# Attention and expert FFN on one core: a new order in TensorE's step, weight splits, routing steps and keep-warm matmuls at other places

### What does this kernel compute?

```python
x = L0_attn_states                                   # (8, 256, 128) f32, 2048 tokens
q, k, v = (tanh(x @ W + b) for W, b in (q, k, v))    # 16 heads of 64
alpha = softmax(causal(q @ k.T / 8)); ctx = alpha @ v
x = layernorm(x + tanh(ctx @ Wo + bo))
aff = x @ centroids.T; assign = argmax(aff); alpha = sigmoid(max(aff))   # 8 experts
h = relu((layernorm(x) * ln_g[e] + ln_b[e]) @ w1[e].T + b1[e])            # e = assign, F = 512
ye = x + h @ w2[e].T + b2[e]
out = layernorm(x + alpha * ye + (1 - alpha) * x)
```

### What does the change do?

Five things move. In TensorE's step the output chunk of pair k - 3 stands before V's unit. The second halves of the q and k weights are split (high part on ScalarE, low part on VectorE) before step 0 instead of at its end, and the output weights are split at the end of step 0 instead of in step 1. In the routing, the variance stands in step 4 at the residual, ahead of the low parts of that step (it was behind them in step 5, but for the last block), the roots in GpSimd's step 4, the layer norm in VectorE's step 4 (it was 7; 6 in the last block), the choice in step 5 (6; 5 in the last block), ranks and slots in step 7 (next block's 0), the scatter one step earlier. Of the 31 matmuls on the identity 8 stay, and 15 come after the table of tiles has been read.

```diff
@@ -60,14 +60,14 @@
                 plan.setdefault(8 * (b - 1) + 1 + h, []).append(("xT", b, h))
             plan.setdefault(8 * (b + 1) + 3 + h, []).append(("attn", b, h))
         plan.setdefault(8 * (b + 1) + 5, []).append(("aff", b, None))
-        plan.setdefault(8 * (b + 1) + (6 if b == blocks - 2 else 8), []).append(("rank", b, None))
+        plan.setdefault(8 * (b + 1) + (6 if b == blocks - 2 else 7), []).append(("rank", b, None))
     return {k: v for k, v in plan.items() if k < 8 * blocks}
 
 
 WORK_BANKS = 2
 WARM_MATMULS = 8
 KEEP_WARM = 6
-KEEP_WARM_ROWS = 31
+KEEP_WARM_ROWS = (8, 15)
 
 
 def attention_moe(nc, x, Wq, bq, Wk, bk, Wv, bv, Wo, bo, cen, ln_g, ln_b, w1, b1, w2, b2, out):
@@ -453,10 +453,10 @@
                     sum_xT(s)
                 if s >= 1 and i == 3:
                     add_attn(s - 1)
-                if s >= 1 and i == (4 if s == BLOCKS - 1 else 5):
+                if s >= 1 and i == 4:
                     root(s - 1)
-                if s >= 2 and 1 <= i <= BLOCK_TILES:
-                    scatter(s - 2, i - 1)
+                if s >= 2 and i < BLOCK_TILES:
+                    scatter(s - 2, i)
             for t in range(BLOCK_TILES):
                 scatter(BLOCKS - 2, t)
             root(BLOCKS - 1)
@@ -536,6 +536,8 @@
             high_weights(2, 0)
             act.wait_ge(small_ready, 1)
             tanh_qk(0)
+            high_weights(0, 1)
+            high_weights(1, 1)
             act.wait_ge(consts_ready, 2)
             for m in value_units(-1):
                 tanh_v(m)
@@ -551,23 +553,20 @@
                 exp_scores(k)
                 if k + 1 < GROUPS:
                     tanh_qk(k + 1)
-                if k == 1:
-                    act.wait_ge(wout_loaded, 16)
-                    act.copy(w_hi[3][:], stage[:, 3 * HD:4 * HD]).then_inc(wout_hi_ready, 1)
                 if k == GROUPS - 1:
                     high_probs(k)
                 if k >= 2:
                     high_ctx(k - 2)
                 if k < GROUPS - 1:
                     high_probs(k)
-                if s >= 1 and i == (6 if s == BLOCKS - 1 else 7):
+                if s >= 1 and i == 6:
                     exp_gate(s - 1)
                 for m in value_units(k):
                     if m < GROUPS:
                         tanh_v(m)
                 if k == 0:
-                    high_weights(0, 1)
-                    high_weights(1, 1)
+                    act.wait_ge(wout_loaded, 16)
+                    act.copy(w_hi[3][:], stage[:, 3 * HD:4 * HD]).then_inc(wout_hi_ready, 1)
             high_ctx(GROUPS - 2)
 
             wbv = wb[:].rearrange("p (e c) -> p e c", e=E)
@@ -722,7 +721,7 @@
                 link(dve.tensor_tensor(y[:, 2 * h:2 * h + 2, :], beside, x_all[:, at:at + 2, :], ALU.add))
                 dve.sem_inc(beside_drained, 1)
                 link(stats_of((2 * h, 2 * h + 1)))
-                if h == 1 and blk == BLOCKS - 2:
+                if h == 1:
                     moments()
 
             def last_residual():
@@ -837,6 +836,8 @@
             dve.wait_ge(bv_loaded, 16)
             split_bv(0)
             low_weights(2, 0)
+            low_weights(0, 1)
+            low_weights(1, 1)
             for m in value_units(-1):
                 split_v(m)
             split_bv(1)
@@ -874,21 +875,16 @@
                     if m < GROUPS:
                         split_v(m)
                 if k == 0:
-                    low_weights(0, 1)
-                    low_weights(1, 1)
-                if k == 1:
                     dve.wait_ge(wout_hi_ready, 1)
                     dve.tensor_tensor(w_lo[3][:], stage[:, 3 * HD:4 * HD], w_hi[3][:], ALU.subtract).then_inc(wout_split, 1)
-                if 1 <= s < BLOCKS - 1 and i == 5:
-                    moments()
-                if s >= 1 and i == (5 if s == BLOCKS - 1 else 6):
+                if s >= 1 and i == 4:
+                    layer_norm_1(s - 1)
+                if s >= 1 and i == 5:
                     choose(s - 1)
                     scale_gate(s - 1)
-                if s >= 1 and i == (6 if s == BLOCKS - 1 else 7):
-                    layer_norm_1(s - 1)
-                if s >= 2 and i == 0:
-                    place(s - 2)
-                    place_slots(s - 2)
+                if 1 <= s < BLOCKS - 1 and i == 7:
+                    place(s - 1)
+                    place_slots(s - 1)
             low_ctx(GROUPS - 2)
             normalise(GROUPS - 1)
             place(BLOCKS - 2)
@@ -1205,11 +1201,11 @@
                     contexts(k - 1)
                 if k >= 2:
                     turn_ctx(k - 2)
+                if k >= 3:
+                    project_out(k - 3)
                 for m in value_units(k):
                     if m < GROUPS:
                         project_v(m)
-                if k >= 3:
-                    project_out(k - 3)
 
             def turn_weights(n):
 
@@ -1246,10 +1242,14 @@
             last.then_inc(work_filled[b], 1)
             for n in range(9, 16):
                 turn_weights(n)
+
+            def keep_warm(count):
+
+                for n in range(count):
+                    pe.matmul(ps_ctx[:, 0, 0:P], ident[:], ident[:], start=True, stop=True)
+
             pe.wait_ge(scatter_begun, 1)
-            for n in range(KEEP_WARM_ROWS):
-                pe.matmul(ps_ctx[:, 0, 0:P], ident[:], ident[:], start=True, stop=True)
-
+            keep_warm(KEEP_WARM_ROWS[0])
 
             def turn_n(j):
 
@@ -1282,6 +1282,7 @@
             pe.wait_ge(turn_drained, 2 * E)
             pe.wait_ge(table_ready, 1)
             experts = table_row(0, mybir.EngineType.PE, E - 1)
+            keep_warm(KEEP_WARM_ROWS[1])
             for j in range(-1, TILES + 1):
                 if j + 1 < TILES:
                     turn_n(j + 1)
```

### What does the profiler show before the change?

One profiled execution on the slowest core, in us unless ns is written; L12 is line 12 of the kernel. 1 busy time (PEld: TensorE's weight loads), 2 busy tenths in 40 slices (PEclk: granted clock), 3 DMA queues, 4 the chain that ended last, 5 costly groups with the idle time before them and its releaser, 6 DMA issues.

```text
span 302.8 us, 7501 instructions
## 1 busy us (share of the span) xinstructions
PE 277.8 (92%) x2846; PEld 233.7 (77%) x2846; DVE 230.1 (76%) x573; ACT 228.9 (76%) x430; POOL 107.8 (36%) x141
## 2 busy tenths in 40 slices
PE   7889899999999999989999999998888789999960
PEld 7658677878887887868888777876676679999960
DVE  2789976776778779997877999786897705988980
ACT  4599787888798778877877888886866608888860
POOL 7033211312332232363523226535116510655552
PEclk9999999999999999999999999999999999999995
DMA  6869999970000000000000000000001055666500
GB/s 194 227 193 353 303 274 274 277 175 2 2 3 0 2 0 2 3 10 11 11 9 2 0 2 12 9 11 11 1 2 38 19 164 181 204 205 209 185 32 1
DMA packets 31719, 27.37 MB, mean 90 GB/s; under 512 B 1771, under 2 KB 25270, under 8 KB 31684
## 3 DMA queue, kind: packets, MB, share of 16 engines
q1 hardware_dynamic: 29828, 24.48, 29.2%
q0 software_dynamic: 1248, 2.14, 2.2%
q10 hardware_dynamic: 608, 0.28, 0.4%
HBM read 9.46 MB, written 11.78 MB: 70 GB/s over the span
## 4 chain that ended last, share of the span: by engine, by line
PE 57%; DVE 27%; ACT 8%; issue 4%; POOL 2%; POOLq 0%; DVEq 0%; ACTq 0%
DVE p_lo L681 8%; PE ps_scores L1267 7%; PE ps_work L1014 5%; PE ps_scores L1068 5%; PE ps_work L1015 4%; PE ps_work L1016 4%; PE ps_scores L1062 3%; PE ps_work L1009 3%; PE ps_scores L1278 3%; PE ps_proj L1278 3%; ACT p_hi L505 3%; PE ps_ctx L1097 3%; PE ps_ctx L1099 2%; PE ps_ctx L1098 2%; DVE ctxn L674 2%
## 5 line engine op out<-in xcount | busy, mean ns | idle before, releaser
L419 POOL TENSOR_SCALAR_AFFINE_SELECT probs<-probs 128x512 f32<-128x512 f32 x64 | 47.9, 770 | 123.5 <-ACT probs L498 123.5
L498 ACT ACTIVATE probs<-ps_scores,log_factor 128x1024 f32<-128x1024 f32 x64 | 54.2, 899 | 14.3 <-PE ps_scores L1062 14.2
L681 DVE TENSOR_TENSOR p_lo<-probs,p_hi 128x1024 f16<-128x1024 f32 x64 | 59.2, 966 | 5.6 <-ACT p_hi L505 5.2
L505 ACT CAST p_hi<-probs 128x1024 f16<-128x1024 f32 x64 | 50.2, 837 | 2.0 <-POOL probs L419 2.0
L1068 PE MATMUL ps_scores<-w2T 64*128 64x256 f32 x256 | 50.2, 389 | 0.0
L1062 PEld LDWEIGHTS ps_scores<-w2T 64*128 64x128 f32 x256 | 35.5, 186 | 13.1 <-issue 11.6
L1097 PEld LDWEIGHTS ps_ctx<-v_hi,p_hi 128*128 128x128 f16 x384 | 34.7, 98 | 12.5 <-issue 7.4
L483 ACT ACTIVATE w2T<-ps_work,small 128x512 f32<-128x512 f32 x64 | 40.9, 694 | 2.5 <-PE ps_work L1016 2.4
L1062 PE MATMUL ps_scores<-w2T 64*128 64x128 f32 x256 | 42.0, 284 | 0.0
L1097 PE MATMUL ps_ctx<-v_hi,p_hi 128*128 128x65 f16 x384 | 38.4, 195 | 3.6 <-DVE p_lo L681 2.2
L1098 PE MATMUL ps_ctx<-v_lo,p_hi 128*128 128x64 f16 x384 | 38.2, 193 | 0.0
(11 more groups left out here) (194 smaller groups left out, 649.9 us busy)
## 6 DMA issues: line engine op xcount, KB each, us to landing
slots<-fill SPq DMA_DIRECT2D x4, 2244.0 KB, 21.3
w1n<-wb SPq DMA_DIRECT2D x23, 259.0 KB
w2n<-in_L_ffn_w_dram SPq DMA_DIRECT2D x1, 2048.0 KB, 14.9
w2n<-slots SPq DMA_DIRECT2D x19, 66.0 KB, 2.2
x_all<-in_L_attn_states_dram SPq DMA_DIRECT2D x1, 768.0 KB, 7.8
wb<-in_L_attn_Wq_dram SPq DMA_DIRECT2D x2, 256.0 KB, 3.6
wb<-in_L_attn_Wk_dram SPq DMA_DIRECT2D x2, 256.0 KB, 4.0
wb<-in_L_attn_Wv_dram SPq DMA_DIRECT2D x2, 256.0 KB, 4.0
```

What stands on the lines that cost most here:

```text
L419: pool.affine_select(out=v, in_=v, compare_op=ALU.is_ge, fill=0.0, base=0, pattern=[[0, 4], [1, P]], channel_multiplier=-1).then_inc(probs ...
L498: act.activation(probs[:, g % 2, cols], ps[:, cols], ACT.Exp, scale=DH ** -0.5, bias=log_factor[:]).then_inc(exp_done, 1)
L505: act.copy(p_hi[:, g % 2, cols], probs[:, g % 2, cols]).then_inc(p_hi_ready, 1)
L681: dve.tensor_tensor(p_lo[:, g % 2, cols], probs[:, g % 2, cols], p_hi[:, g % 2, cols], ALU.subtract).then_inc(probs_ready, 1)
```

### How long did it take before?

| what | us |
|---|---|
| median of the runs | 305.71 |
| time of the profiled execution | 304.93 |
| span of the profiled execution | 302.8 |
| TensorE busy in the span | 277.8 (92%) |
| VectorE busy | 230.1 (76%) |
| ScalarE busy | 228.9 (76%) |
| 10 to 24 us: TensorE, VectorE busy of 14 | 12.32, 10.84 |
| 24 to 40 us: TensorE, VectorE busy of 16 | 14.66, 15.36 |
| 40 to 190 us: TensorE, VectorE busy of 150 | 148.17, 120.82 |
| 190 to 222 us: TensorE, VectorE busy of 32 | 29.50, 25.04 |
| gathered slots, from issue on the SP queue to landing (median) | 2.2 |

### What was expected?

TensorE was taken as busy for 148.17 of 150 us from 40 to 190 us, VectorE as pacing 24 to 40 us. Opening, experts and routing: 305.7 - 1.8 - 1.0 + 0.3 = 303.2 us, range 300.8 to 305.4 us.

### What happened to the run time?

The kernel now needs 1.7% less time.

The changed kernel takes 300.43 us (median of four runs, 299.73 to 300.71) against 305.67 us (305.31 to 305.88): the ratio is 0.9826, 95% interval 0.9807 to 0.9846. The profiled execution took 300.31 us, its span is 298.3 us.

The account below looks back on a forecast made before the run.

Parts of the forecast that it names:

- the routing: Attention blocks: variance and layer norm in step 4 lose about 0.7 us in each of three blocks; 0.3 us lost in sum.
- TensorE's order: Attention, 40 to 190 us: output chunk ahead of V's unit brings nothing by itself, TensorE being busy 148.17 of 150 us.
- The loss: Step 4 of blocks: late low parts of the probabilities and the 1.72 us layer norm cost about 0.7 us in each of three.
- the price: Step 4 of the last block: 0.82 us without work on the chain; blocks 1 and 2 were to get this too.
- The relief: Layer norm leaves the chain at the attention's end, and VectorE's full steps 7, 0 and 1 are relieved; no separate size.
- V's bank: TensorE's step, 40 to 190 us: bank long drained, so the new order brings nothing there.
- The opening: 24 to 40 us, VectorE setting the pace: moved weight splits take about 2.1 us off its chain, counted as 1.8 us.
- The matmuls on the identity: Before the experts: with 8 + 15 matmuls and the table read between, the first tile starts about 1 us earlier.

### Why was the prediction right and wrong?

The prediction was 303.2 us, 2.5 us faster; the time is 300.43 us, 5.24 us faster and below the forecast range. The main cause of the gain is that VectorE no longer falls behind TensorE in the attention: the two moves of its side work, tried one at a time, brought 3.4 of the 5.24 us, the routing steps 2.00 us (from 305.72 to 303.72 us) and the weight splits 1.42 us (to 304.30 us), and its share of the chain that ended last fell from 27% to 9%. The forecast missed mainly by the routing, which came out 2.3 us better than forecast, and by TensorE's order, 0.7 us better.

- The routing was forecast as a loss of 0.3 us: 0.7 us lost in step 4 of each of three blocks, 2.1 us, and so 1.8 us won back at the end of the attention and in VectorE's full steps 7, 0 and 1. The loss is the step that failed. With the routing moved alone, step 4 cost 0.42 us in the first routed block and the next step gave 0.26 us back; the block behind it lost 0.44 and got 0.27 us, the last block, whose variance stood in step 4 already, lost nothing: 0.33 us in all. The layer norm that I feared in step 4 costs nothing measurable: with it put back the kernel takes 300.62 us. Before, VectorE had waited for TensorE at that very place, 5.7 us in three waits, of which 0.3 us are left. What I took as the price, 0.82 us without work in the last block, stayed there (0.81 us) and did not come to the other two; there TensorE has V of the next block to project, which may be why, but that was not tried.
- The relief was there and about as large as the sum gave it, some 2.2 us in the trace: the step from 18 to 19 fell from 7.89 us to TensorE's 6.5 us, 0.5 us came behind step 31 and most of the rest in the last block's first steps. I had not seen how it comes about: the old places put variance, choice, layer norm, gate and slots end to end ahead of the steps that split the next input. VectorE was busy there for 26.26 of 27.17 us, after the change for 20.60 of 25.77 us. With gate and slots put back the kernel takes 303.08 us, in the main because the layer norm then waits 3.46 us for the scatter of the block before, which still reads those rows.
- TensorE's new order was forecast to bring nothing, since TensorE was busy for 148.17 of 150 us. That failed too, at a smaller size: with the old order put back the kernel takes 301.16 us, 0.73 us more, and the traces differ by 0.68 us at step 4, where V's second unit waits 0.51 us for the drain of the turned context and the output chunk now fills that wait. The traces have 0.64 us more in small pieces over the later steps, about 0.05 us in each of a dozen, of unknown cause. V's bank was said to be long drained, which holds in the other steps; the trace of the kernel before has the wait in step 4, 0.49 us.
- The opening was forecast at 1.8 us, from two splits that leave VectorE's full stretch. The mechanism held and the term was a little too large: alone it brought 1.42 us (304.30 us), 1.55 us in the trace. The split of the output weights that took the place of 2.15 us lasts 1.65 us there, against the 1.14 us that it took in the kernel before. So VectorE's full stretch lost 2.15 + 1.14 - 1.65 = 1.64 us and not the 2.1 us of the forecast, an estimate from these rows.
- The matmuls on the identity were forecast at 1.0 us: alone they brought 1.30 us (304.42 us; interval 0.55 to 1.53 us) by the medians and 0.82 us at the first tile in the trace. The mechanism held, though TensorE stood idle for 1.62 us where it reads the table, instead of 0.72 us as before: from the request of the first slots to the first turned tile 2.46 us instead of 3.29 us, at a granted clock of 1.00.

Measured one by one, the four parts sum to 1.42 + 2.00 + 1.30 + 0.73 = 5.45 us, against 5.24 us measured together; each has some tenths of uncertainty.

### What carries over to other kernels?

An engine that is not the bottleneck by share can still set the time where its side work is strung end to end: add up its busy time over the few steps in a row that hold it, not over the stage, and look for the first step that is longer than the bottleneck's own work. Before pricing side work that a step is to take in, see whether the engine waits in that step: the layer norm filled such a wait. When side work is moved, move its producer and consumer with it, as the layer norm in step 4 needs the scatter before it to be gone. Where one engine's order has a step with a double load on a shared bank, put independent work between the two uses, and cost that step, not the usual one.

### What did the runs show of the hardware?

Between the matmuls on the identity and its next matmul TensorE reads the 23 entries of the table into registers. With 8 matmuls ahead of it TensorE was then idle for 1.62 us, with 31 ahead for 0.72 us. The profile names no releaser for either (it says "issue"); that the read is what takes the time, and that more matmuls hide more of it, is argued from the program and not shown by a run.

In the profiled execution of the kernel with the layer norm put back, TensorE's granted clock fell to half, 1.2 GHz, after 1.63 us without work, while the changed kernel kept 1.00 after an idle stretch of 1.62 us at the same place. The profiled executions of the seven other kernels stood idle there for 1.62 or 1.63 us as well and turned the weights behind it in 2.52 us, like the changed one; so the length of this idle stretch does not by itself decide it. Busy times by stretch with the layer norm put back (stretch, its length, then TensorE, weight loads, VectorE, ScalarE, GpSimd, with counts; then granted clock, DMA share, GB/s), and the turned weights behind it:

```profile
229.00:232.00 3.00, 1.37 (x13) 1.14 (x14) 2.54 (x17) 1.40 (x3) 2.10 (x3) 0.97 0.17 51
232.00:234.00 2.00, 2.00 (x18) 2.00 (x19) 1.43 (x9) 0.58 (x1) 0.57 (x1) 0.50 0.00 0
```

```profile
231.99 0.21 PE L1153 MATMUL ps_work<-chosen,before 128*128 128x32 bf16 x1 [1.63 <-DVE chosen L780]
...
232.27 3.83 PE L1217 MATMUL ps_scores<-ident,w2n 128*128 128x128 f32 x20
```

The same place in the changed kernel:

```profile
231.27 0.19 PE L1153 MATMUL ps_work<-chosen,before 128*128 128x32 bf16 x1 [1.62 <-DVE chosen L780]
...
231.53 2.52 PE L1217 MATMUL ps_scores<-ident,w2n 128*128 128x128 f32 x20
```

The 20 matmuls took 3.83 us there and 2.52 us in the changed kernel; that execution, 301.46 us, is the slowest of the four of its kernel.
